# Softmax statistics of a transformer layer: factors on ScalarE with a bias, products on GpSimd, scalings with two multipliers

## Chip, cores and metric

One NeuronCore of a Trainium2 chip runs the whole kernel. The metric is device time in microseconds (us) of one execution; kernels are compared by the median of their runs. PE is TensorE (matmuls), DVE is VectorE, ACT is ScalarE, POOL is GpSimd, and SP issues the DMAs.

## What is computed

One layer, post-norm, on 2048 tokens of width 128, in float32: causal attention with 16 heads of size 64 (keys and values come through a latent projection), a residual sum, a layer norm, a gated feed-forward part whose operands are rounded blockwise to FP4, a second residual sum and a layer norm.

```python
latent_kv = x @ w_kv_down
kv = latent_kv @ w_kv_up                 # k and v, 16 heads of 64
q = (x @ w_q)
att = einsum(q, k) * HEAD_SIZE ** -0.5   # masked to the lower triangle
att = softmax(att, axis=-1)
x = layernorm(x + (att @ v) @ w_out)
h = silu(fp4_linear(x, w_gate)) * fp4_linear(x, w_up)
x = layernorm(x + fp4_linear(h, w_down))
```

## The kernel before

The heads are worked on in 8 pairs, p = 0 to 7; the two heads of a pair lie in the two halves of the partitions. The 2048 query rows form 16 tiles of 128, and two tiles make a group g = 0 to 7. Within a pair the groups come in the order 4, 0, 5, 1, 6, 2, 7, 3 (pair 0 has 0, 1, 4, 5, 2, 3, 6, 7). The keys of a row tile are cut into chunks of 512 columns (c = 0 to 3): groups 0 and 1 have one chunk, groups 2 and 3 two, 4 and 5 three, 6 and 7 four. So six of eight groups have several chunks, 48 groups in all.

A pair goes through these steps. P projects q and k (four steps, each filling two PSUM banks; `pcopy` copies them out on ACT or DVE) and V projects the values. For each group and chunk, S makes the scores of both heads; DVE takes the negated row maximum of the chunk (`max`, line 797), and ACT takes exp of the scores minus that maximum into `probs`, with the row sum of the chunk (`exp`, line 709). Since each chunk has its own maximum, a group of several chunks needs a correction:

- F, on DVE: the least negated maximum over the chunks (line 805) and its difference to each chunk's (`shift`, line 807);
- X, on ACT: exp of `shift` gives `factor`, one instruction (line 716);
- N, on DVE: `factor` times the row sums (820), their total (823), its reciprocal (825), and `scales`, which is `factor` times the reciprocal (827).

A group of one chunk needs only the reciprocal (816). Then `scale`, on POOL (line 641), multiplies every row piece of `probs` in place by its entry of `scales`; a piece has up to 512 columns, and group 7 has 16 such pieces. T transposes the scaled rows on PE (line 1005), `tcopy` copies them out of PSUM (ACT or DVE), M multiplies them by the values (line 1023), `ycopy` copies the result (ACT), O applies the output weights (line 1037), and `add` adds to the residual (DVE, line 898). When a group of the last pair has been added, its layer norm and feed-forward steps follow, mixed with the rest of the attention: `ln0a`, `q0` and `q1` (seven quantising steps each, on DVE), `fin0`, `fin1` and `rs0`, `rs1` on POOL, and so on.

The scores, projections and transposes go through a ring of 7 PSUM banks in the order in which PE uses them; a bank must have been read before PE may fill it again. Every engine works through its own list in order. The lists come from a planner that runs when the kernel is built (`lay_out`): it holds a duration for each step and, at each turn, takes the step with the earliest start, shifted by a number per kind of step (`LEAN`, in nanoseconds) and, where ACT would change its function table, by `HOLD`. An instruction that waits holds up everything behind it on its engine.

SP loads the weights of the next pair as soon as the old ones have been used; the output weights of a pair (`w_op`, one buffer) are loaded after the last O of the pair before.

Of the kernel before, what the change touches and what calls it, by code (L numbers as in the profile page):

```python
# [90 lines left out]
class Step:  # L91
# [13 lines left out]
HOLD = {"PE": 50, "ACT": 0}  # L105
# [3 lines left out]
LEAN = {"ycopy": 150, "S": -300, "pcopy": -300, "turn0": -300, ("pcopy", "DVE"): 200, "e1": -150, "turn1": -75,  # L109
        "P": -75, "silu": -75, "tc0": -75, "sum": -75, "e0": -300, ("tcopy", "DVE"): 200, "max": -150,  # L110
        "vcopy": -75, "F": 300, "add": -150, "down": -300, "X": 75, "prod": 75, "V": 75, "ln0a": 150, "ln1a": 600,
        "ln0b": -75, "M": -75, "q1": 75, "O": -75, "ln1b": -75, "tc1": 150, "up": -75}
# [101 lines left out]
def max_of(it):  # L214

    return ("max",) + (it[:4] if it[0] in BOTH_HEADS else it)


def attention_steps(steps):
# [5 lines left out]
    for p in range(PAIRS):  # L225
# [12 lines left out]
        for g in ORDERS_OF_PAIRS[p]:  # L238
# [21 lines left out]
            if nc > 1:  # L260
                steps[("F", p, g)] = Step(("DVE",), 420, [max_of(e[1:]) for e in exps], 1)
                steps[("X", p, g)] = Step(("ACT",), 130, [("F", p, g)], 0, mode="exp")
                steps[("N", p, g)] = Step(("DVE",), 730, [("X", p, g)] + exps, 1)
            else:
                steps[("N", p, g)] = Step(("DVE",), 160, exps, 1)
# [108 lines left out]
for _e in ORDERS:  # L374
    for _it in ORDERS[_e]:
        if _it[0] == "M" and _it[3] != units_of(_it[2])[-1]:
            continue
        _n = 4 if _it[0] == "scale" else 3 if _it[0] == "N" and n_chunks(_it[2]) > 1 else 0 if _it[0] == "N" else 1
        _counts[_it[0]] = NTH[_it] = _counts.get(_it[0], 0) + _n
        if _it[0] == "N":  # L380
            _counts["scales"] = NTH[("scales",) + _it[1:]] = _counts.get("scales", 0) + 1
# [7 lines left out]
def count(it):  # L389

    return NTH[it]


def block_kernel(nc, x, w_kv_down, w_kv_up, w_q, w_out, w_gate, w_up, w_down, out):
# [3 lines left out]
    with ExitStack() as ctx:  # L398
# [34 lines left out]
        shift = sb("shift", [P, NG, GT, 2, 4])  # L433
        factor = sb("factor", [P, NG, GT, 2, 4])
        scales = sb("scales", [P, NG, GT, 2, 4])
# [45 lines left out]
        wo_loaded = sem("wo_loaded")  # L481
# [9 lines left out]
        shift_ready = sem("shift_ready")  # L491
        factor_ready = sem("factor_ready")
        stat_step = sem("stat_step")
        scales_ready = sem("scales_ready")
# [73 lines left out]
        def _(sp):  # L568
# [7 lines left out]
            def load_o(p):  # L576
                sp.dma_start(w_op[:, :], w_out[bass.ds(p * P, P), :]).then_inc(wo_loaded, 16)
# [13 lines left out]
            load_o(0)  # L591

            wait_filled(sp, ("P", 0) + PROJECTIONS[-1])
            load_qk(1)
            for p in range(1, PAIRS):
# [5 lines left out]
                wait_filled(sp, ("O", p - 1, ORDERS_OF_PAIRS[p - 1][-1]))  # L601
                load_o(p)
# [7 lines left out]
        def _(pool):  # L610
# [23 lines left out]

            def scale_rows(p, g, c):
                pool.wait_ge(scales_ready, count(("scales", p, g)))
# [514 lines left out]
```

## Time and profile before

| | us |
|---|---|
| runs | 914.68, 914.5 (median 914.59) |
| the profiled execution | 914.94 |
| its span, from the first to the last instruction | 913.1 |
| outside the span in that execution | 1.8 |

| engine | busy us | share of the span |
|---|---|---|
| PE | 858.5 | 94% |
| DVE | 695.9 | 76% |
| ACT | 669.5 | 73% |
| POOL | 436.5 | 48% |

Busy time is the time in which an engine works on an instruction, or is blocked inside one; PE's is modelled from the records of pipelined matmuls. A chain of waits is followed back from the last instruction to what released each step, so it tells which engine set the end in a stretch. "Issue" in it is time in which the engine waited for nothing that the profile shows. Numbers like 495.55 are us from the start of the span.

### The profile page before, as it was taken

The numbers are of one execution on the slowest core, as the hardware profiler recorded it, in microseconds if no ns is written. First come the engines' busy times: TensorE is split into PE (matmuls) and PEld (weight loads), VectorE is DVE, ScalarE is ACT, GpSimd is POOL, SyncE is SP. The second block draws the span as 40 slices with busy tenths as digits, with TensorE's granted clock in tenths as the row PEclk, the third lists the DMA queues.
The fourth block names the chain that finished last, engine by engine and source line by source line (L and its number), as shares of the span: only waits on it lengthen the run. The fifth ranks groups of instructions, "written<-read, shape, count | busy, mean of one in ns | idle before, by whom it ended". The sixth has DMA issues, their size and how long they took to land.

```text
span 913.1 us, 25066 instructions
## 1 busy us (share of the span) xinstructions
PE 858.5 (94%) x9993; PEld 555.7 (61%) x9993; DVE 695.9 (76%) x1484; ACT 669.5 (73%) x1911; POOL 436.5 (48%) x720
## 2 busy tenths in 40 slices
PE   7899999989999999989998999999999999998964
PEld 3465666546755666647754676557765766566643
DVE  3898676987698766987589666877587767988884
ACT  3987687857698777867596677977597767996633
POOL 0164834663405941663437342483437540549533
PEclk9999999999999999999999999999999999998986
DMA  3000000000000000000000000000000000000000
GB/s 86 8 5 2 8 2 8 2 8 1 8 2 1 8 2 8 2 6 3 8 1 1 8 2 8 2 8 2 8 2 2 3 1 4 2 2 7 14 1 29
DMA packets 10114, 6.45 MB, mean 7 GB/s; under 512 B 784, under 2 KB 10000, under 8 KB 10000
## 3 DMA queue, kind: packets, MB, share of 16 engines
q1 hardware_dynamic: 10000, 4.85, 1.9%
q8 instruction: 81, 1.33, 0.6%
q14 instruction: 33, 0.27, 0.1%
HBM read 3.75 MB, written 1.05 MB: 5 GB/s over the span
## 4 chain that ended last, share of the span: by engine, by line
PE 84%; DVE 4%; POOL 4%; ACT 4%; issue 3%; DMA 1%; SPq 0%; ACTq 0%; POOLq 0%; DVEq 0%
PE ring L980 27%; PE y_ps L1023 25%; PE ring L1005 15%; PE ring L950 7%; PE ring L1037 3%; PE ring L962 3%; POOL probs L641 3%; ACT probs L709 2%; PE ring L1118 1%; PE ring L1100 1%; DVE negmax L797 1%; PE ring L988 1%; DMA resid<-in_L_attn_x_dram 1%; POOL rstd L646 1%; POOL x_lat L657 1%
## 5 line engine op out<-in xcount | busy, mean ns | idle before, releaser
L641 POOL TENSOR_SCALAR probs<-probs,scales 128x512 f32<-128x512 f32 (+3 forms) x640 | 394.7, 642 | 376.6 <-DVE scales L827 346.3
L709 ACT ACTIVATE probs<-ring,negmax 128x512 f32<-128x512 f32 (+3 forms) x640 | 389.6, 636 | 43.2 <-DVE negmax L797 37.1
L797 DVE TENSOR_REDUCE negmax<-ring 128x1 f32<-128x512 f32 (+3 forms) x576 | 309.3, 604 | 29.6 <-PE ring L980 23.9
L980 PE MATMUL ring<-kT,qT 64*128 64x512 f32 (+3 forms) x1280 | 283.3, 555 | 5.5 <-ACT probs L709 4.1
L1023 PE MATMUL y_ps<-turned,v 128*64 128x256 f32 (+1 forms) x2304 | 259.1, 372 | 0.0
L1023 PEld LDWEIGHTS y_ps<-turned,v 128*64 128x64 f32 x2304 | 158.8, 137 | 76.9 <-issue 6.6
L980 PEld LDWEIGHTS ring<-kT,qT 64*128 64x128 f32 x1280 | 113.7, 186 | 118.2 <-issue 89.7
L785 DVE COPY turned<-ring 128x512 f32<-128x512 f32 (+1 forms) x228 | 139.8, 662 | 59.2 <-PE ring L1005 57.0
L683 ACT COPY turned<-ring 128x512 f32<-128x512 f32 (+1 forms) x348 | 171.0, 579 | 11.5 <-PE ring L1005 10.8
L1005 PE MATMUL ring<-ident,probs 64*128 64x64 f32 x4352 | 160.1, 226 | 10.0 <-issue 5.0
L1005 PEld LDWEIGHTS ring<-ident,probs 64*128 64x128 f32 x4352 | 147.7, 140 | 26.6 <-issue 20.5
L709 ACT ACTIVATION_READ_ACCUMULATOR probs<-ring,negmax 128x1 f32 x640 | 139.7, 218 | 0.0
L756 ACT COPY yT<-y_ps 128x256 f32<-128x256 f32 x64 | 24.8, 388 | 66.0 <-PE y_ps L1023 66.0
L1037 PE MATMUL ring<-w_op,yT 128*64 128x128 f32 x512 | 41.6, 283 | 11.2 <-issue 11.2
L1037 PEld LDWEIGHTS ring<-w_op,yT 128*64 128x64 f32 x512 | 28.3, 137 | 31.2 <-issue 24.3
L794 DVE TENSOR_REDUCE negmax<-ring 128x2 f32<-128x1024 f32 (+3 forms) x32 | 32.3, 1046 | 4.9 <-PE ring L980 4.0
L785 DVE COPY v<-ring 128x512 f32<-128x512 f32 x16 | 11.1, 692 | 32.0 <-PE ring L962 31.7
L950 PE MATMUL ring<-x_lat,w_qp 128*64 128x512 f32 x128 | 33.9, 653 | 0.0
L646 POOL TENSOR_TENSOR rstd<-veps,neg_half 128x2 f32<-128x2 f32 x16 | 12.3, 771 | 40.8 <-DVE veps L874 40.7
L807 DVE TENSOR_TENSOR shift<-lowest,negmax 128x12 f32<-128x12 f32 (+2 forms) x48 | 30.5, 635 | 1.6
L950 PE MATMUL ring<-x_lat,w_kp 128*64 128x512 f32 x128 | 30.9, 602 | 0.0
L962 PE MATMUL ring<-w_vp,x_lat 128*64 128x128 f32 x512 | 30.7, 273 | 0.0
(94 smaller groups left out, 556.5 us busy)
## 6 DMA issues: line engine op xcount, KB each, us to landing
resid<-in_L_attn_x_dram SPq DMA_DIRECT2D x2, 512.0 KB, 4.7
out_dram<-ffn SPq DMA_DIRECT2D x8, 128.0 KB, 1.8
w_qp<-in_L_attn_w_q_dram SPq DMA_DIRECT2D x8, 64.0 KB, 1.9
w_kp<-in_L_attn_w_kv_up_dram SPq DMA_DIRECT2D x8, 64.0 KB, 2.1
w_vp<-in_L_attn_w_kv_up_dram SPq DMA_DIRECT2D x8, 64.0 KB, 2.0
w_op<-in_L_attn_w_out_dram SPq DMA_DIRECT2D x8, 64.0 KB, 1.9
ffn<-in_L_ffn_w_down_dram SPq DMA_DIRECT2D x1, 176.0 KB, 2.9
ffn<-in_L_ffn_w_gate_dram SPq DMA_DIRECT2D x1, 128.0 KB, 3.3
```

The source lines that it names most:

```text
L641: pool.tensor_scalar(row, row, scales[:, g, t, h, c:c + 1], 1.0, ALU.mult, ALU.mult).then_inc(rows_scaled, 1)
L683: return act.copy(to, frm)
L709: act.activation(probs_of[g][:, t, h, a:a + m], banks[bank_of(use, h)][:, 0:m], ACT.Exp, bias=negmax[:, g, t, h, c:c + 1], scale=1.0, accu ...
L785: return dve.tensor_copy(to, frm)
L794: ins = dve.tensor_reduce(negmax[:, g, t, :, c], ring[:, b:b + 2, 0:m], AX.X, ALU.max, negate=True)
L797: ins = dve.tensor_reduce(negmax[:, g, t, h, c:c + 1], banks[bank_of(use, h)][:, 0:m], AX.X, ALU.max, negate=True)
L950: ins = pe.matmul(banks[to[k]][cols, :], lhs[:, cols], rhs[:, a:a + BANK], start=True, stop=True)
L962: ins = pe.matmul(banks[bank_of(it, t // 4)][a:a + HEAD, (t % 4) * P:(t % 4 + 1) * P], latT[:, j * P + a:j * P + a + HEAD], w_vp[:, :], st ...
L980: ins = pe.matmul(into[h][:, 0:m], qT[rows, i * P:(i + 1) * P], kT[rows, a:a + m], start=True, stop=not end)
L1005: ins = pe.transpose(banks[bank_of(it, half)][:, at:at + HEAD], probs_of[g][rows, t, h, j * P:(j + 1) * P], ident[rows, rows])
L1023: ins = pe.matmul(y_ps[h * HEAD:(h + 1) * HEAD, lo:GQ], v[:, j, h * HEAD:(h + 1) * HEAD], turned_of(p, g, u)[:, a:a + GQ - lo], start=(j = ...
L1037: ins = pe.matmul(banks[bank_of(it)][a:a + HEAD, t * P:(t + 1) * P], yT[place % 2][:, t * P + a:t * P + a + HEAD], w_op[:, :], start=True, ...
```

## The change

F keeps only the reduction over the chunks. X now makes the factor directly, exp(lowest − negmax), by the bias operand of ACT: one instruction for each of two row tiles and two heads, four per group where there was one. The product of factors and row sums becomes a step of its own, R, on POOL. N on DVE keeps the total and the reciprocal. The scalings of the rows take two multipliers, the reciprocal and the factor, where the second was the constant 1.0. `scales` and `shift` are gone. `w_op` gets a second buffer, so the weights of pair p+1 are loaded after the last O of pair p−1. The planner's durations for F, X, R and N, its table `LEAN` and its number `HOLD` for ACT are new, which moves steps on all engines.

```diff
-HOLD = {"PE": 50, "ACT": 0}
+HOLD = {"PE": 50, "ACT": -500}
-LEAN = {"ycopy": 150, "S": -300, "pcopy": -300, "turn0": -300, ...
+LEAN = {"ycopy": 75, "S": -300, "pcopy": 600, "turn0": -300, ...
-                steps[("F", p, g)] = Step(("DVE",), 420, ...
-                steps[("X", p, g)] = Step(("ACT",), 130, [("F", p, g)], 0, mode="exp")
-                steps[("N", p, g)] = Step(("DVE",), 730, [("X", p, g)] + exps, 1)
+                steps[("F", p, g)] = Step(("DVE",), 200, ...
+                steps[("X", p, g)] = Step(("ACT",), 850, [("F", p, g)], 0, mode="exp")
+                steps[("R", p, g)] = Step(("POOL",), 300, [("X", p, g)] + exps, 0)
+                steps[("N", p, g)] = Step(("DVE",), 420, [("R", p, g)], 1)
...
-        w_op = sb("w_op", [P, C])
+        w_op = [sb(f"w_op{k}", [P, C]) for k in range(2)]
...
+            def products(p, g):
+                ...
+                pool.wait_ge(factor_ready, count(("X", p, g)))
+                pool.tensor_tensor(rowsum[:, g, :, :, 0:nc_], factor[:, g, :, :, 0:nc_], rowsum[:, g, :, :, 0:nc_],
+                                   ALU.mult).then_inc(product_ready, 1)
...
-                        pool.tensor_scalar(row, row, scales[:, g, t, h, c:c + 1], 1.0, ALU.mult,
+                        by = factor[:, g, t, h, c:c + 1] if n_chunks(g) > 1 else 1.0
+                        pool.tensor_scalar(row, row, inverse[:, g, t, h:h + 1], by, ALU.mult,
                                            ALU.mult).then_inc(rows_scaled, 1)
...
-                act.activation(factor[:, g, :, :, 0:nc_], shift[:, g, :, :, 0:nc_],
-                               ACT.Exp).then_inc(factor_ready, 1)
+                for t in range(GT):
+                    for h in range(2):
+                        ins = act.activation(factor[:, g, t, h, 0:nc_], negmax[:, g, t, h, 0:nc_], ACT.Exp,
+                                             bias=lowest[:, g, t, h:h + 1], scale=-1.0)
+                ins.then_inc(factor_ready, 1)
...
-                dve.tensor_tensor(shift[:, g, :, :, 0:nc_],
-                                  lowest[:, g, :, :].unsqueeze(3).to_broadcast([P, GT, 2, nc_]),
-                                  negmax[:, g, :, :, 0:nc_], ALU.subtract).then_inc(shift_ready, 1)
...
-                dve.tensor_tensor(rowsum[:, g, :, :, 0:nc_], factor[:, g, :, :, 0:nc_], rowsum[:, g, :, :, 0:nc_],
-                                  ALU.mult).then_inc(stat_step, 1)
...
-                dve.tensor_tensor(scales[:, g, :, :, 0:nc_], factor[:, g, :, :, 0:nc_],
-                                  inverse[:, g, :, :].unsqueeze(3).to_broadcast([P, GT, 2, nc_]),
-                                  ALU.mult).then_inc(scales_ready, 1)
+                dve.wait_ge(product_ready, count(("R", p, g)))
+                dve.tensor_reduce(total[:, g, :, :], rowsum[:, g, :, :, 0:n_chunks(g)], AX.X,
+                                  ALU.add).then_inc(total_ready, 1)
```

What the new lists look like is shown at two places. The first is DVE at the end of a middle pair, from the `add` of group 5 to the first scores of the next pair. Before, F and N of group 3 stand together:

```order
L898 TENSOR_TENSOR resid<-ring,resid 128x256
L805 TENSOR_REDUCE lowest<-negmax 128x4
L807 TENSOR_TENSOR shift<-lowest,negmax 128x4x2
L820 TENSOR_TENSOR rowsum<-factor,rowsum 128x4x2
L823 TENSOR_REDUCE total<-rowsum 128x4
L825 RECIPROCAL inverse<-total 128x4
L827 TENSOR_TENSOR scales<-factor,inverse 128x4x2
L884 TENSOR_SCALAR kT<-ring 128x512
```

Now, on DVE from the copies of the next pair's projections on, the total of group 3 comes later:

```order
L888 TENSOR_SCALAR qT<-ring 128x512
L888 TENSOR_SCALAR kT<-ring 128x512
L801 COPY turned<-ring 128x8x64 x5
L801 COPY turned<-ring 128x6x64
L813 TENSOR_REDUCE negmax<-ring 128x1 x6
L830 TENSOR_REDUCE total<-rowsum 128x4
L833 RECIPROCAL inverse<-total 128x4
L813 TENSOR_REDUCE negmax<-ring 128x1 x6
```

The three instructions with two SBUF inputs are gone there, and the total of group 3 has moved behind the first six maxima of the next pair. The second place is PE in pair 0, after the scores of groups 0 and 1. Before, the second half of k is projected at once (w_kp):

```order
L980 MATMUL ring<-kT,qT 128x512 x2
L985 MATMUL ring<-tables_b 128x64 x2
L988 MATMUL ring<-tables_b 128x64 x2
L950 MATMUL ring<-x_lat,w_kp 64x512 x4
L962 MATMUL ring<-w_vp,x_lat 64x128 x16
```

Now the transposes of group 0's scaled rows stand in between:

```order
L984 MATMUL ring<-kT,qT 128x512 x2
L989 MATMUL ring<-tables_b 128x64 x2
L992 MATMUL ring<-tables_b 128x64 x2
L1009 MATMUL ring<-ident,probs 128x64 x12
L954 MATMUL ring<-x_lat,w_kp 64x512 x4
L966 MATMUL ring<-w_vp,x_lat 64x128 x16
```

Those transposes need the four scalings of group 0 on POOL, so the projection behind them does too. From the projections of pair 4 to those of pair 7 the list of PE is the same as before, step for step.

## Rows read from the trace of the kernel before

**Rows 1.** The page: the chain that ended last, by engine

```profile
PE 84%; DVE 4%; POOL 4%; ACT 4%; issue 3%; DMA 1%; SPq 0%; ACTq 0%; POOLq 0%; DVEq 0%
```

**Rows 2.** Windows: from:to, length, then busy us (count) by engine, PEclk, DMA

```profile
85.97:185.72 99.75, 98.80 (x1218) 64.08 (x1216) 74.40 (x162) 75.13 (x218) 60.83 (x101) 1.00 0.02 5
...
392.19:495.44 103.25, 98.91 (x1218) 64.43 (x1216) 79.61 (x162) 76.70 (x224) 48.58 (x81) 1.00 0.02 4
495.44:600.39 104.95, 100.63 (x1218) 64.94 (x1216) 79.60 (x163) 76.71 (x224) 48.56 (x81) 0.98 0.02 4
600.39:699.94 99.55, 98.69 (x1218) 64.31 (x1216) 74.36 (x162) 76.80 (x224) 48.56 (x81) 1.00 0.02 5
...
779.85:873.17 93.32, 85.36 (x865) 57.22 (x862) 80.40 (x192) 70.56 (x176) 56.41 (x83) 0.95 0.02 6
```

**Rows 3.** The chain in order of time: start us, us, what

```profile
198.40 3.56 PE ring L1005 x108
...
403.18 3.56 PE ring L1005 x108
...
508.12 3.56 PE ring L1005 x108
...
607.69 3.55 PE ring L1005 x108
```

**Rows 4.** Timelines by engine: start us, us, instruction, count [idle before <-releaser]

```profile
495.55 6.18 DVE L807 TENSOR_TENSOR shift<-lowest,negmax 128x8 f32<-128x8 f32 x1
...
499.79 1.93 POOL L641 TENSOR_SCALAR probs<-probs,scales 128x384 f32<-128x384 f32 x3
...
502.33 0.66 PE L1037 MATMUL ring<-w_op,yT 128*64 128x128 f32 x8 [3.46 <-issue]
...
600.49 0.38 DVE L807 TENSOR_TENSOR shift<-lowest,negmax 128x8 f32<-128x8 f32 x1
...
599.50 4.71 POOL L641 TENSOR_SCALAR probs<-probs,scales 128x512 f32<-128x512 f32 x7
```

**Rows 5.** DVE lines one by one: count, duration ns min/median/max

```profile
L807 DVE TENSOR_TENSOR shift<-lowest,negmax x48: 168/176/6192, 44.0 to 812.4; 128x12 f32<-128x12 f32 x16, 128x8 f32<-128x8 f32 x16, 128x16 f32<-128x16 f32 x16
...
L805 DVE TENSOR_REDUCE lowest<-negmax x48: 147/160/171, 43.8 to 812.2; 128x4 f32<-128x12 f32 x16, 128x4 f32<-128x8 f32 x16, 128x4 f32<-128x16 f32 x16
...
L825 DVE RECIPROCAL inverse<-total x48: 177/178/179, 48.4 to 818.3; 128x4 f32<-128x4 f32 x48
```

**Rows 6.** Windows after a stop of PE (columns as in rows 2)

```profile
192.62:198.40 5.78, 5.78 (x26) 2.54 (x28) 2.14 (x6) 1.97 (x4) 5.16 (x8) 0.70 0.02 4
```

**Rows 7.** ACT's three neighbouring X late in the span, and its exp on 128 columns

```profile
815.94 0.42 ACT L716 ACTIVATE factor<-shift 128x8 f32<-128x8 f32 x3
...
L709 ACT ACTIVATE probs<-ring,negmax 128x128 f32<-128x128 f32 x64 | 23.4, 383 | 0.3 <-DVE negmax L797 0.3
```

**Rows 8.** POOL: two constants (min/median/max ns); one multiplier from memory (busy us, mean ns)

```profile
L652 POOL TENSOR_SCALAR nbias<-mean_scaled x16: 192/193/837, 779.7 to 909.8; 128x2 f32<-128x2 f32 x16
...
L641 POOL TENSOR_SCALAR probs<-probs,scales 128x512 f32<-128x512 f32 x448 | 306.5, 706 | 346.3 <-DVE scales L827 346.3
...
L641 POOL TENSOR_SCALAR probs<-probs,scales 128x128 f32<-128x128 f32 x64 | 23.4, 379 | 20.8 <-DVE scales L816 20.8
```

**Rows 9.** Timelines of the first pair: DVE, POOL, PE; last the chain's row

```profile
20.28 3.51 DVE L797 TENSOR_REDUCE negmax<-ring 128x1 f32<-128x128 f32 x8
...
23.98 1.64 POOL L641 TENSOR_SCALAR probs<-probs,scales 128x128 f32<-128x128 f32 x4 [20.84 <-DVE scales L816]
...
22.39 1.94 PE L950 MATMUL ring<-x_lat,w_kp 128*64 128x512 f32 x8
...
27.91 12.89 ACT probs L709 x42
```

**Rows 10.** Timeline of DVE: the first six maxima of pair 6

```profile
612.40 2.88 DVE L797 TENSOR_REDUCE negmax<-ring 128x1 f32<-128x512 f32 x6 [0.25 <-PE ring L980]
```

**Rows 11.** Waits of PE between 779.85 and 873.17: us, times, longest

```profile
PE ring L1005 <- POOL probs L641: 4.1, 2, 2.5
```

More of the change, by code:

```diff
@@ L104 @@
 CHANGE = {"PE": 140, "ACT": 1300}
-HOLD = {"PE": 50, "ACT": 0}
+HOLD = {"PE": 50, "ACT": -500}
 TURN, STAY = 55, 25
[L109 to L112, printed above, removed]
+LEAN = {"ycopy": 75, "S": -300, "pcopy": 600, "turn0": -300, ("pcopy", "DVE"): -100, "e1": -75, "turn1": -75,
+        "P": -75, "silu": -75, "tc0": -150, "sum": -75, "e0": -600, ("tcopy", "DVE"): 200, "max": -150, "F": 300,
+        "add": -75, "X": -75, "prod": -75, "ln0a": -1000, "ln1a": -600, "ln0b": -300, "M": -75, "q1": 75,
+        "O": -75, "ln1b": 150, "tc1": -75, "up": -300, "D": 75, "fin0": -300, "fin1": 600, "exp": -75, "R": 600,
+        "scale": -300, "N": 75, "C": 75}
 def feed_forward_steps(steps):
@@ L480, in block_kernel @@
         wv_loaded = sem("wv_loaded")
-        wo_loaded = sem("wo_loaded")
+        wo_loaded = [sem(f"wo_loaded{k}") for k in range(2)]
         ffw_loaded = sem("ffw_loaded")
@@ L591, in _ @@
             load_o(0)
+            load_o(1)
             wait_filled(sp, ("P", 0) + PROJECTIONS[-1])
@@ new lines, in lowest_of_chunks, with inverses @@
+                dve.tensor_reduce(lowest[:, g, :, :], negmax[:, g, :, :, 0:n_chunks(g)], AX.X,
+                                  ALU.min).then_inc(lowest_ready, 1)
+            def inverses(p, g):
+                if n_chunks(g) == 1:
+                    last = [i for i in ORDERS["ACT"] if i[:3] == ("exp", p, g)][-1]
+                    wait_read(dve, ("S",) + last[1:5], last[5])
+                    dve.reciprocal(inverse[:, g, :, :], rowsum[:, g, :, :, 0]).then_inc(inverse_ready, 1)
+                    return
+                dve.wait_ge(product_ready, count(("R", p, g)))
+                dve.tensor_reduce(total[:, g, :, :], rowsum[:, g, :, :, 0:n_chunks(g)], AX.X,
+                                  ALU.add).then_inc(total_ready, 1)
+                dve.wait_ge(total_ready, count(("total", p, g)))
+                dve.reciprocal(inverse[:, g, :, :], total[:, g, :, :]).then_inc(inverse_ready, 1)
@@ L1037, in project_out @@
                         ins = pe.matmul(banks[bank_of(it)][a:a + HEAD, t * P:(t + 1) * P],
-                                        yT[place % 2][:, t * P + a:t * P + a + HEAD], w_op[:, :], start=True, stop=True)
+                                        yT[place % 2][:, t * P + a:t * P + a + HEAD], w_op[p % 2][:, :], start=True, stop=True)
                 ins.then_inc(ring_filled, 1)
```

58 lines of the change are left out of this document (23 added, 35 removed).

## The prediction, made before the changed kernel ran

> **What bounds the kernel now.** I read the chain of waits first: PE is 84% of it [rows 1], so time goes where PE waits or is slow. Then I cut the span at the start of each pair's projections [rows 2]. A middle pair without trouble takes 99.55 us and PE is busy for 98.69 of them; in it nothing else can be the bound, and taking work from DVE, ACT or POOL saves nothing. But two later pairs with the same list of PE take 103.25 and 104.95. The reader is to look for what they have that the other lacks.
>
> The chain in order of time shows it. The stretch from the first projection of a pair to its first transposes is 607.69 − 600.39 = 7.30 us in the good pair. It is 198.40 − 185.72 = 12.68, 403.18 − 392.19 = 10.99 and 508.12 − 495.44 = 12.68 in three others [rows 2, 3]. The timeline of the third names the cause [rows 4]: PE stands for 3.46 us before an O, and `shift` (line 807), eight elements per row, sits in DVE for 6.18 us, from 495.55 to 501.73. POOL's run of scalings ends at 499.79 + 1.93 = 501.72. DVE was held until POOL had nothing left to do. Behind `shift` stand the copies that empty the banks of P, and X with `ycopy` wait for it on ACT; O, and with it PE, stands still until 502.33. The good pair has the same `shift` beside the same scalings and gets through in 0.38 us at 600.49. So it is a matter of phase, but the same three sites would be hit by a program that always runs alike. After the stop, the granted clock averages 0.70 over 5.78 us [rows 6]: part of that stretch is at 1.2 GHz instead of 2.4 GHz, 0.30 × 5.78 = 1.7 us. That is the rest of 12.68 − 7.30 beside the 3.46 and a slower start of O.
>
> **The end of the stalls.** The three stretches exceed the good one by 5.38, 3.69 and 5.38, together **14.45 us**. `shift`, the products and the `scales` instruction are the DVE instructions with two inputs in SBUF, and all three leave DVE. What stays per group is a reduction, a reduction and a reciprocal, each with one input. The first and the last of these never take more than 171 and 179 ns in 48 uses each, some beside POOL's runs, while `shift` goes from 168 to 6192 [rows 5]. So I take the whole 14.45. Its lower bound is zero, if the place and not the form is what is held.
>
> The Trainium skill (SBUF — State Buffer, SBUF: two separate sides) says that VectorE with two SBUF inputs and GpSimd contend for one port pair, which the first to start holds for the whole instruction while the other blocks. By that rule DVE would wait for one scaling at a time; here it waited for 6.18 us, over many of them, so the rule alone gives about 0.7 us per stall, which lies behind PE's projections, and a saving near zero. The measurement decides for the long hold.
>
> **The new waits in a middle pair.** R and N now alternate between POOL and DVE, so I follow the place where this is tightest, the end of a pair. The total of group 7 now stands where F of group 3 stood, behind an `add` that ends when `shift` of the good pair begins, so group 7's 16 scalings start at about 600.8. Seven of them take 4.71 us [rows 4], 0.67 each; 16 take at most 10.8, so R of group 3 is done by about 611.9. DVE asks for it behind the six maxima that end at 612.40 + 2.88 = 615.28 [rows 10]: 3.4 us of slack, and no stall.
>
> The second multiplier is not in this trace. Bounds: nothing, or a whole fixed part again. A scaling with one multiplier from memory takes 706 ns on 512 columns and 379 on 128 [rows 8], so 0.85 per column and a fixed part of 379 − 128 × 0.85 = 270 ns. One of two columns with two constants takes 192 at least. So one operand from memory costs about 80 ns, which I take; 270, the whole fixed part again, is the upper bound. With 80 ns the 16 scalings take 1.3 us more, and 2.1 us of slack are left. POOL, busy for 48.56 of 99.55 us, has room. Cost: **0**.
>
> X is four instructions for one. Three in a row took 0.42 us [rows 7], a step of 0.11 each. A bias from memory may lengthen it: exp on 128 columns with such a bias takes 383 ns, against 0.42 − 2 × 0.10 = 0.20 or so for one X. So the new step lies between 0.11 and 0.11 + 0.18 = 0.29; I take 0.15, near the lower end, since most of the 0.18 must be the 120 columns more. Four take 0.7 us, 0.5 more per group, 3 us per pair. ACT is busy for 76.80 of 99.55, and the places where X now stands (behind the last exp of a group) are ones where ACT then waited for PE or DVE. Cost in a middle pair: 0, and 0.3 us per pair if that cover fails.
>
> The Trainium skill (ScalarE: Activation LUTs, What ACT_TABLE_LOAD costs) gives 280 ns for an activation with a bias pointer and an overlap of 93. By it four take about 0.85 us, 0.65 more per group; with that the first pair's term below would be 1.5 instead of 1.2.
>
> **The first pair.** Here PE is not the bound: the chain follows ACT's exps for 12.89 us from 27.91 on [rows 9]. What delays their start, or adds to ACT among them, is paid in full. PE's new list puts the transposes of group 0 ahead of the second half of P, which started at 22.39. They need group 0's four scalings, 1.64 us on POOL, and these the reciprocal. The reciprocal stood behind eight maxima that end at 23.79; it now stands behind six, about 1.2 earlier (two of about 0.6). So the scalings end near 22.7 + 1.7 = 24.4, the transposes near 24.8, and P starts 2.4 us late. A copy that frees a bank for the last scores now also stands behind that reciprocal: 0.4 more. P, V and the scores of group 4 follow, so ACT's run starts **2.8** late (bounds 0, if the exps find work elsewhere, and 3.5). Then X of groups 4 and 5, eight instructions of 0.15, stands between the exps: **1.2** (0.9 to 2.3). From 50 us on PE is the bound and carries the delay along. Sum +4.0.
>
> **The end.** From 779.85 to the last `add` at 873.17 DVE is busy for 80.40 of 93.32 us and PE for 85.36 at a clock of 0.95 [rows 2]: both nearly full, so a new order can gain or lose but not much. DVE loses three instructions of 0.17 to 0.18 in each of four groups: −2.2. POOL's scalings of the last three groups, 32, are waited for by PE for 4.1 us [rows 11]; at 80 ns more each they take 2.6 longer, of which I charge half, +1.3. The reordered feed-forward steps I take at 0, between −8 and +6: the gain is bounded by the idle time of DVE, 12.9, of which chains of dependent steps keep a part. Sum −0.9.
>
> The second buffer of `w_op` moves a load that nobody waits for in the chain: 0. The load still comes ahead of its use; nothing on SP's queue behind it is waited for.
>
> **Sum.** 914.94 − 14.45 + 4.0 − 0.9 = 903.6 for an execution like the profiled one; the median of the runs is 0.35 lower, so **903 us**.
>
> **Rivals.**
> - *The hold stays* (A). If what is held is any DVE instruction at that place, the minimum's reduction now takes it. For it: the hold comes and goes with phase, at 6.18 or 0.38 us with the same instruction. Against it: the maximum of 171 ns in rows 5. The 14.45 stay, and the +4.0 and −0.9 are paid: 914.6 + 3.1 = 918, slower than before.
> - *The end gains* (B). If the new order recovers half of DVE's idle time there, −6.5, and PE's waits for POOL go too, −4.1 with the +1.3 unpaid: about 891. For it: PE lost clock and waited in that stretch. Against it: the last group's chain is as long as before.
> - *The second multiplier is dear* (C). Over 3.4 / 16 = 0.21 us per scaling DVE waits for R at the end of every pair. At the upper bound, 0.27, it is (16 × 0.27 − 3.4) × 7 = 6.4, and at the end 32 × 0.27 = 8.6 instead of 1.3: 903 + 13.7 = 917. Against it: the 80 ns from rows 8.
> - *The cover of X fails* (D), 0.3 per pair and more in the first: 906 to 908; inside the forecast's own range.
>
> **Chances.** Forecast with D 0.60 (its own range 897 to 909), B 0.22 (887 to 897), A 0.10, C 0.08. The range reaches down to 890 and up to 914, which leaves out a part of B, and A and C. A measurement of this kernel tells about 2%, 18.3 us, from no change: faster means under 896.3, slower over 932.9. Under 896.3 lies most of B and little else: 0.20. Over 932.9 C would need 0.4 us per scaling: 0.02. The rest, 0.78, is within 2%.
>
> **What would show it.** Right: no DVE instruction of the statistics over 0.3 us; every middle pair near 99.55 and 7.30 from P to T; no clock below 1.0 at the pairs' starts; P's second half in pair 0 about 2.8 us later, and the first pair 4 us longer; a scaling of 512 columns at about 0.78 us. Wrong: a held reduction at those places (A), totals that wait for POOL (C), the stretch behind pair 7's projections much shorter than before (B), or a first pair that costs nothing.

## The result, and the profile after

The changed kernel takes 913.44 us (median of 43 runs, 911.71 to 916.18). The kernel before, timed beside it, takes 918.32 (42 runs, 907.62 to 928.32). The ratio is 0.997, 95% interval 0.9956 to 0.9984: a gain of 0.3%, where 903 us and 1.3% were forecast. That ratio leaves out runs more than 1.5% above the fastest of their kernel, which here are runs of before; the plain medians give 0.995.

The two kernels scatter differently. In the six sessions of this study the kernel before ran between 898.2 and 929.0 us, with medians of 902.05, 910.26, 913.48, 918.32, 922.93 and 924.28, while the changed kernel came out at 913.44 and, in another session, 913.47. So the change gains something beside three of these medians and nothing beside the other three. Experiments are compared below with the changed kernel's 913.4. It was timed in two sessions only; in two others, variants of it whose edit changed nothing came out at 913.2 and 913.4, so it seems to stand there as well.

The profiled execution took 913.49 us, its span is 911.6. From the page, busy times and the chain by engine (before: [rows 1]):

```profile
PE 857.2 (94%) x9993; PEld 554.4 (61%) x9993; DVE 651.3 (71%) x1350; ACT 694.2 (76%) x2043; POOL 487.8 (54%) x768
...
PE 82%; ACT 6%; DVE 5%; POOL 4%; issue 2%; DMA 1%; SPq 0%; ACTq 0%; POOLq 0%; DVEq 0%
```

DVE lost 45 us of work, ACT gained 25 and POOL 51, and PE is still the bound. The windows of the changed kernel, cut at the first projection of each pair (columns as in [rows 2]; the last one reaches from pair 7's first projection to the end):

```profile
9.43:91.21 81.78, 75.48 (x681) 41.35 (x682) 60.81 (x125) 66.00 (x209) 34.24 (x56) 0.96 0.02 4
...
91.21:191.95 100.74, 98.95 (x1220) 64.17 (x1218) 70.19 (x143) 77.66 (x231) 58.83 (x92) 1.00 0.02 5
191.95:293.68 101.73, 100.73 (x1246) 65.33 (x1244) 76.09 (x156) 84.13 (x252) 49.55 (x73) 1.00 0.02 4
...
592.44:691.89 99.45, 98.59 (x1220) 64.23 (x1218) 70.91 (x146) 79.48 (x240) 55.44 (x86) 1.00 0.02 5
...
691.89:911.60 219.71, 184.19 (x1996) 123.78 (x1992) 161.10 (x346) 146.05 (x395) 113.08 (x175) 0.92 0.02 6
```

The kernel before with the same cuts, first and last section:

```profile
9.86:85.80 75.94, 72.25 (x682) 39.69 (x683) 64.86 (x141) 62.16 (x191) 24.68 (x43) 1.00 0.02 4
...
699.77:913.10 213.33, 184.42 (x1996) 125.26 (x1992) 161.69 (x362) 142.95 (x379) 103.68 (x162) 0.92 0.02 7
```

Pairs 1 to 6 took 699.77 − 85.80 = 613.97 us and now take 691.89 − 91.21 = 600.68: 13.3 saved. The first pair pays back 81.78 − 75.94 = 5.8, the last section 219.71 − 213.33 = 6.4. The first projection comes 0.4 earlier, and −13.3 + 5.8 + 6.4 − 0.4 = −1.5, the difference of the spans. These sections come from one trace of each kernel. Three questions follow: what ended the stalls, what made the end long, and what made the first pair long.

### The profile page after: what moved, and what is told of

Same layout as the page of the kernel before. It is cut to its first block, busy times and chain, and to the rows that moved or that the text cites. A ratio compares the mean times of both kernels' runs of the same rounds, so it can differ in the third digit from the quotient of the medians.

```text
span 911.6 us, 25110 instructions
## 1 busy us (share of the span) xinstructions
PE 857.2 (94%) x9993; PEld 554.4 (61%) x9993; DVE 651.3 (71%) x1350; ACT 694.2 (76%) x2043; POOL 487.8 (54%) x768
## 4 chain that ended last, share of the span: by engine, by line
PE 82%; ACT 6%; DVE 5%; POOL 4%; issue 2%; DMA 1%; SPq 0%; ACTq 0%; POOLq 0%; DVEq 0%
PE ring L984 25%; PE y_ps L1027 24%; PE ring L1009 15%; PE ring L954 7%; ACT probs L722 4%; PE ring L1041 3%; PE ring L966 3%; POOL probs L652 3%; PE ring L1104 2%; PE ring L1122 1%; DVE negmax L813 1%; PE ring L1112 1%; PE ring L992 1%; DVE stats L873 1%; POOL rstd L657 1%
## 5 line engine op out<-in xcount | busy, mean ns | idle before, releaser
L652 POOL TENSOR_SCALAR probs<-probs,inverse,factor 128x512 f32<-128x512 f32 (+3 forms) x576 | 404.5, 720 | 69.3 <-DVE inverse L833 69.3
L984 PE MATMUL ring<-kT,qT 64*128 64x512 f32 (+3 forms) x1280 | 286.4, 559 | 8.1 <-ACT probs L722 3.2
L801 DVE COPY turned<-ring 128x512 f32<-128x512 f32 (+1 forms) x237 | 144.5, 658 | 54.9 <-PE ring L1009 52.9
L696 ACT COPY turned<-ring 128x512 f32<-128x512 f32 (+1 forms) x339 | 165.8, 580 | 15.3 <-PE ring L1009 14.6
L642 POOL TENSOR_TENSOR rowsum<-factor,rowsum 128x12 f32<-128x12 f32 (+2 forms) x48 | 10.3, 215 | 228.5 <-ACT factor L731 228.5
L652 POOL TENSOR_SCALAR probs<-probs,inverse 128x128 f32<-128x128 f32 (+3 forms) x64 | 32.8, 530 | 22.2 <-DVE inverse L827 21.9
L830 DVE TENSOR_REDUCE total<-rowsum 128x4 f32<-128x12 f32 (+2 forms) x48 | 7.7, 159 | 50.5 <-POOL rowsum L642 50.5
L731 ACT ACTIVATE factor<-negmax,lowest 128x3 f32<-128x3 f32 (+2 forms) x192 | 41.2, 327 | 0.3 <-DVE lowest L820 0.3
L902 DVE TENSOR_TENSOR resid<-ring,resid 128x256 f32<-128x256 f32 x64 | 26.7, 416 | 9.4 <-PE ring L1041 8.8
```

The source lines that it names most:

```text
L652: pool.tensor_scalar(row, row, inverse[:, g, t, h:h + 1], by, ALU.mult, ALU.mult).then_inc(rows_scaled, 1)
L696: return act.copy(to, frm)
L731: ins = act.activation(factor[:, g, t, h, 0:nc_], negmax[:, g, t, h, 0:nc_], ACT.Exp, bias=lowest[:, g, t, h:h + 1], scale=-1.0)
L801: return dve.tensor_copy(to, frm)
L984: ins = pe.matmul(into[h][:, 0:m], qT[rows, i * P:(i + 1) * P], kT[rows, a:a + m], start=True, stop=not end)
```

## Experiments on the stalls

The statistics on DVE in the changed kernel, instruction by instruction (count: min/median/max ns; before: [rows 5]):

```profile
L820 DVE TENSOR_REDUCE lowest<-negmax x48: 129/158/171, 44.4 to 818.1; 128x4 f32<-128x12 f32 x16, 128x4 f32<-128x8 f32 x16, 128x4 f32<-128x16 f32 x16
...
L830 DVE TENSOR_REDUCE total<-rowsum x48: 129/160/172, 48.7 to 824.0; 128x4 f32<-128x12 f32 x16, 128x4 f32<-128x8 f32 x16, 128x4 f32<-128x16 f32 x16
...
L833 DVE RECIPROCAL inverse<-total x48: 177/178/180, 48.9 to 824.2; 128x4 f32<-128x4 f32 x48
```

Nothing is held, and the stretch from projection to transposes is 7.4 us in every pair but one (8.3). But is it the form of the instruction or its place?

**The kernel before once more** (no edit).

> The kernel before once more, unchanged, for a second trace of it. If the hold of the shift instruction is a matter of phase that differs from execution to execution, the stretches from projection to transposes that were 12.68, 10.99 and 12.68 us lie at other pairs or in another number, and the rest is 7.3 to 7.4 us. If the program always runs alike, the same three pairs show the same three lengths within 0.1 us.

This execution took 916.04 us. The timeline of its DVE around three pairs' ends, and PE's at the last of them:

```profile
186.35 6.15 DVE L807 TENSOR_TENSOR shift<-lowest,negmax 128x8 f32<-128x8 f32 x1
...
492.25 6.15 DVE L807 TENSOR_TENSOR shift<-lowest,negmax 128x8 f32<-128x8 f32 x1
...
697.68 6.15 DVE L807 TENSOR_TENSOR shift<-lowest,negmax 128x8 f32<-128x8 f32 x1
...
704.43 0.33 PE L1037 MATMUL ring<-w_op,yT 128*64 128x128 f32 x2 [3.42 <-issue]
```

The holds lie at pairs 2, 5 and 7; in the first trace they lay at pairs 2, 4 and 5 [rows 2, 3]. So they are not the same in every execution. They made their stretches 3.6 to 6.3 us longer; at that price none to six of them would cover 898 to 929 us. An execution at either end was not traced, so that count stays an estimate. Nor is it chance alone: in one session all seven runs lay between 918 and 929 us, in another six of seven between 898 and 902.3. What lasts through a session and sets this was not found.

**`shift` in another form, on the lists of before:**

```diff
-                dve.tensor_tensor(shift[:, g, :, :, 0:nc_],
-                                  lowest[:, g, :, :].unsqueeze(3).to_broadcast([P, GT, 2, nc_]),
-                                  negmax[:, g, :, :, 0:nc_], ALU.subtract).then_inc(shift_ready, 1)
+                for t in range(GT):
+                    for h in range(2):
+                        ins = dve.tensor_scalar(shift[:, g, t, h, 0:nc_], negmax[:, g, t, h, 0:nc_], -1.0,
+                                                lowest[:, g, t, h:h + 1], ALU.mult, ALU.add)
+                ins.then_inc(shift_ready, 1)
```

> The kernel before with one part changed: shift is made by four DVE instructions with one tensor input and a multiplier-like scalar from memory (negmax times -1 plus lowest), one for each row tile and head, in place of one instruction with two tensor inputs. Lists, products and scales stay. Theory of the form (two tensor inputs in SBUF are what is held): no DVE instruction of line 807 over 0.8 us, the stretches from projection to transposes 7.3 to 8 us in every pair, and a time of about 900 us (913.1 - 14.45 + 1.8 outside the span), unless a product takes the hold over. Rival (the place is held, or a scalar from memory counts as a second input): one of the four stands for 3 to 12 us and the time stays at 912 to 925.

914.99 us (911.24 to 926.51), before in that session 922.93, ratio 0.989 (0.982 to 0.996). At a pair's end, DVE and POOL:

```profile
495.74 2.51 DVE L809 TENSOR_SCALAR shift<-negmax,lowest 128x2 f32<-128x2 f32 x4
...
494.86 4.72 POOL L641 TENSOR_SCALAR probs<-probs,scales 128x512 f32<-128x512 f32 x7
```

Here the four instructions advance by about 0.67 us each, which is POOL's step (4.72 / 7): each seems to wait for one scaling to end, and 47 of the 192 take over 0.6 us. The long hold is gone and the stretches are 7.4 to 7.6 us, as the theory of the form had it, but middle pairs take 101.2 us, one instruction takes 1.40, and the 900 us did not come. So one tensor input does not keep an instruction free of POOL; it changes how it waits.

**`shift` moved to ACT as a bias, on the lists of before:**

```diff
-                dve.wait_ge(lowest_ready, count(("F", p, g)))
-                dve.tensor_tensor(shift[:, g, :, :, 0:nc_],
...
-                act.activation(factor[:, g, :, :, 0:nc_], shift[:, g, :, :, 0:nc_],
-                               ACT.Exp).then_inc(factor_ready, 1)
+                for t in range(GT):
+                    for h in range(2):
+                        ins = act.activation(factor[:, g, t, h, 0:nc_], negmax[:, g, t, h, 0:nc_], ACT.Exp,
+                                             bias=lowest[:, g, t, h:h + 1], scale=-1.0)
```

> The kernel before with one part of the change alone: shift is gone from DVE and the factors come from ACT with a bias, four instructions per group. Products, scales, scalings and all lists stay as before. Theory of the form: with the held instruction gone from the pairs' ends, the stretches from projection to transposes are 7.3 to 8 us, save where a product (two inputs, the next on DVE) is held for some us as once before (2.23 us); time 902 to 910. Rival (only the new order keeps DVE clear of POOL's run): the product takes the hold over, 5 to 6 us at three or so pairs, time 914 to 922.

906.75 us (904.40 to 908.55). The kernel before ran at 902.05 in that session, so this is no gain over it there: the ratio is 1.007 (1.004 to 1.010). The rival's hold came, yet not its price. DVE, ACT and PE at one pair's end:

```profile
494.59 4.43 DVE L819 TENSOR_TENSOR rowsum<-factor,rowsum 128x8 f32<-128x8 f32 x1 [1.80 <-ACT factor L718]
...
493.61 0.88 ACT L718 ACTIVATE factor<-negmax,lowest 128x2 f32<-128x2 f32 x4
494.35 0.39 ACT L759 COPY yT<-y_ps 128x256 f32<-128x256 f32 x1
...
500.33 0.37 PE L1004 MATMUL ring<-ident,probs 64*128 64x64 f32 x5 [0.31 <-issue]
```

The product is now held for 4.43 us at five pairs' ends, but PE waits 0.31 us only, and no stretch exceeds 7.8 us: `ycopy` no longer stands on ACT behind an X that waits for the held instruction, so O runs in time. So most of what a hold cost in the kernel before seems to be the queue behind it, over two engines, and not the hold itself.

**The old `shift` put back into the changed kernel**, its result unread, behind the reduction of F:

```diff
+                dve.wait_ge(lowest_ready, count(("F", p, g)))
+                dve.tensor_tensor(shift[:, g, :, :, 0:n_chunks(g)],
+                                  lowest[:, g, :, :].unsqueeze(3).to_broadcast([P, GT, 2, n_chunks(g)]),
+                                  negmax[:, g, :, :, 0:n_chunks(g)], ALU.subtract)
```

and, in a kernel of its own, a control with one input there:

```diff
+                dve.tensor_scalar(shift[:, g, :, :, 0:n_chunks(g)], negmax[:, g, :, :, 0:n_chunks(g)],
+                                  -1.0, 1.0, ALU.mult, ALU.mult)
```

> The changed kernel with one instruction added on DVE behind each reduction of F: the old shift (lowest minus negmax, two tensor inputs in SBUF), whose result nobody reads. Theory of the form: at the pairs' ends it starts beside POOL's 16 scalings (11.8 us) and is held there at some of them, 0.4 us where it gets through and up to 11.8 us where it doesn't; PE stands and its clock falls behind that, and the time rises by 5 us or more over 913.4. Rival (the new order alone removed the stalls): no such instruction over 0.8 us and the time within 1 us of 913.4.

> The control to the run with the old shift added: at the same place an instruction of the same shape with one tensor input and two constants, whose result nobody reads. Theory of the form: none of these 48 instructions over 0.3 us, time 913 to 915. Rival (any further DVE instruction at that place is held or costs): holds of several us here too, and the same rise as with two inputs.

913.24 and 912.50 us: no rise, so the expectation of my theory missed. The added `shift`, all 48 of them:

```profile
L824 DVE TENSOR_TENSOR shift<-lowest,negmax x48: 167/172/782, 45.6 to 819.6; 128x12 f32<-128x12 f32 x16, 128x8 f32<-128x8 f32 x16, 128x16 f32<-128x16 f32 x16
```

Its timeline, and POOL's:

```profile
395.34 0.17 DVE L824 TENSOR_TENSOR shift<-lowest,negmax 128x8 f32<-128x8 f32 x1
...
395.37 0.80 POOL L653 TENSOR_SCALAR probs<-probs,inverse,factor 128x512 f32<-128x512 f32 x1 [1.63 <-DVE inverse L838]
```

In the new lists the total of group 7 stands directly ahead of F of group 3, so POOL's run starts behind `shift` (395.37 after 395.34) and not some 4 us ahead of it. In the kernel before, eight maxima and an `add` lay between the two: N of group 7 ended at 488.97 and `shift` of group 3 began at 495.55. The control has a hold of its own, where DVE works beside POOL's product of the weights:

```profile
284.92 0.75 DVE L823 TENSOR_SCALAR shift<-negmax 128x8 f32<-128x8 f32 x1
...
284.86 0.79 POOL L669 TENSOR_TENSOR ffn<-ffn 128x352 f32<-128x352 f32 x1 [18.34 <-DVE ffn L867]
```

**All old operations on the new lists**: `shift`, products and `scales` on DVE, one X, one multiplier, and POOL's step R left empty. The edit restores the removed lines of the change in all pairs; only the lists stay.

> The changed kernel's lists on every engine, with the old operations in all pairs: shift, products and scales on DVE with two inputs, one X, one multiplier. Theory that the lists alone clear the middle pairs: no DVE instruction of the statistics over 1 us at the pairs' ends, stretches from projection to transposes 7.4 us, the end near 216 us, time 907 to 911. Theory that the operations are needed: shift or a product is held for 4 to 6 us at three or more pairs and the time is above 914.

906.85 us (906.59 to 907.96, 10 runs), before in that session 910.26, ratio 0.998 (0.995 to 1.001). Its `shift`, that of one pair's end beside POOL's run, and the window of a middle pair:

```profile
L846 DVE TENSOR_TENSOR shift<-lowest,negmax x48: 167/174/782, 46.4 to 814.1; 128x12 f32<-128x12 f32 x16, 128x8 f32<-128x8 f32 x16, 128x16 f32<-128x16 f32 x16
```
```profile
391.63 0.18 DVE L846 TENSOR_TENSOR shift<-lowest,negmax 128x8 f32<-128x8 f32 x1
...
391.61 10.49 POOL L662 TENSOR_SCALAR probs<-probs,scales 128x512 f32<-128x512 f32 x16 [3.42 <-DVE scales L873]
```
```profile
490.13:589.60 99.47, 98.61 (x1220) 64.25 (x1218) 73.81 (x164) 75.85 (x222) 48.44 (x80) 1.00 0.02 5
```

Here `shift` and POOL's run start within 0.02 us of each other, and it is not held. With the old operations the new lists give the same middle pair, and none of the ten runs shows the price of a hold. So the order is enough to end the long hold, and the operations are not needed for it. The whole kernel is 6.6 us faster than with the new operations: in the traces the first two pairs are 2.6 us shorter (179.92 after 182.52) and the last section 3.7 (216.00 after 219.71). On the lists of before, the bias alone had ended most of that price as well, so the order is one way and not the only one. Which of the planner's numbers moves N of group 7 was not tried.

## Experiments on the end

**Old numbers in the last pair and the feed-forward part**, new operations; then old operations there too:

```diff
-            lean = LEAN.get(it[0], 0)
+            was = it[0] in FEED or it[0] in PAIRED and it[1] == LAST
+            LEAN, HELD = (LEAN_OLD, HOLD_OLD) if was else (LEAN_NEW, HOLD)
+            lean = LEAN.get(it[0], 0)
```

In every kernel with old numbers, the second half of turn1 also waits for the down step of the group before, so that a buffer is not refilled early.

> The changed kernel, with the old LEAN and HOLD for the steps of the last pair and of the feed-forward part, the new operations kept everywhere. In the changed kernel the stretch from the last pair's first projection to the end is 219.72 us, before it was 213.38. Theory of the order: the new numbers cost those 6.3 us, so the stretch comes back to 213 to 215 us and the time to about 907.5. Rival (the operations cost them: X of 0.86 us per group on ACT, products in POOL's queue, 83 ns more per scaling): the stretch stays at 218 us or more and the time at 912 or more.

> The changed kernel, with the old operations and the old numbers in the last pair (shift on DVE, one X, products and scales on DVE, one multiplier) and old numbers in the feed-forward part; pairs 0 to 6 keep the new operations and numbers. Both theories of the end (order or operations) expect the last stretch at 213 to 214.5 us, and a time of about 907: only here is the difference of 6.3 us undone in both ways. If it stays above 217, what comes before the last pair causes it.

920.53 and 906.25 us: with the new operations the old numbers make the end longer still, so the theory of the order missed. **Old operations in the last pair on the new lists**, all and each of the three alone.

The removed lines come back under a condition, as here for the multiplier (BACK is the last pair):

```diff
+                        if p == BACK and n_chunks(g) > 1:
+                            pool.tensor_scalar(row, row, scales[:, g, t, h, c:c + 1], 1.0, ALU.mult,
+                                               ALU.mult).then_inc(rows_scaled, 1)
+                            continue
```

> The changed kernel with its own lists on every engine, but in the last pair the old operations: shift on DVE and one X per group, products and scales on DVE, one multiplier. So far the last stretch is 219.72 us with new operations and new numbers, 225.56 with new operations and old numbers, 211.37 with old operations and old numbers. Theory 1 (the operations cost it, on any list): with the old ones the stretch falls to 213 to 215 us on the new lists too, time about 907. Theory 2 (the new lists are what is long; they only fit the new operations better than the old lists do): the stretch stays at 218 to 220 us, time 912 to 914.

> The changed kernel with its lists, but in the last pair the products are made on DVE ahead of the total, not on POOL. If products that queue on POOL behind scalings and layer norm steps are what makes the end long, the last stretch falls from 219.7 by 3 us or more; if X or the lists are, it stays within 1 us.

> The changed kernel with its lists, but in the last pair shift is made on DVE and the factors by one X per group instead of four with a bias (0.25 us on ACT instead of 0.86). If ACT's time for the factors makes the end long, the last stretch falls from 219.7 by 2 us or more (seven groups of 0.6 us, most of them beside other work, make 4.2 at most); if POOL or the lists do, it stays within 1 us.

> The changed kernel with its lists, but in the last pair scales is made on DVE and the scalings take one multiplier (692 ns on 512 columns instead of 775). The last three groups have 32 scalings, so POOL is 2.7 us shorter there. If POOL's scalings set the end, the last stretch falls from 219.7 by 1.5 to 2.7 us, less 0.2 us per group on DVE; if not, it stays within 1 us.

The last section of each, from the windows: `last_old`, `mixed_last`, `end_old_operations`, `end_one_multiplier`, one fence for each kernel:

```profile
693.02:918.58 225.56, 184.61 (x1996) 126.16 (x1992) 160.33 (x349) 142.43 (x392) 117.26 (x175) 0.91 0.02 6
```
```profile
693.04:904.41 211.37, 182.38 (x1996) 124.08 (x1992) 161.52 (x362) 143.09 (x381) 109.41 (x169) 0.94 0.02 6
```
```profile
692.68:909.04 216.36, 183.13 (x1996) 123.39 (x1992) 164.61 (x364) 142.14 (x377) 105.26 (x169) 0.92 0.02 6
```
```profile
692.97:908.67 215.70, 183.51 (x1996) 124.17 (x1992) 162.09 (x352) 146.31 (x395) 106.94 (x175) 0.93 0.02 6
```

| last section, us (median of the kernel) | new lists | old numbers |
|---|---|---|
| new operations | 219.71 (913.44) | 225.56 (920.53) |
| old operations | 216.36 (910.72) | 211.37 (906.25) |

Products on DVE (914.35) and one X (913.23) change nothing by their medians; their traced sections, 218.2, are what the changed kernel showed in its second trace (218.1). One multiplier alone (910.44) gives the whole 3 us that all old operations give. Its price is in the groups by shape of the changed kernel: busy us, mean ns of one (before: [rows 8]).

```profile
L652 POOL TENSOR_SCALAR probs<-probs,inverse,factor 128x512 f32<-128x512 f32 x432 | 327.6, 775 | 69.3 <-DVE inverse L833 69.3
...
L652 POOL TENSOR_SCALAR probs<-probs,inverse,factor 128x128 f32<-128x128 f32 x48 | 21.1, 450 | 0.0
...
L652 POOL TENSOR_SCALAR probs<-probs,inverse 128x512 f32<-128x512 f32 x16 | 10.9, 692 | 0.0
...
L652 POOL TENSOR_SCALAR probs<-probs,inverse 128x128 f32<-128x128 f32 x16 | 5.7, 366 | 19.0 <-DVE inverse L827 19.0
```

A second multiplier costs 775 − 692 = 83 and 450 − 366 = 84 ns; beside `all_old_operations`, where the same scalings take one multiplier and 697 and 372 ns, it is 78. From 78 us into the section on, POOL makes 48 scalings with two multipliers, 48 × 0.083 = 4.0 us, mixed with layer norm steps that wait in its queue: 3 of the 4 are paid. The other 4.5 (910.72 − 906.25) is the order, which is worse for the old operations and 7.1 better for the new ones than the old numbers. Its size is rough: the two medians are of different sessions, and with old operations and old numbers the section came out between 210.0 and 213.9 us in four traces, so by the sections it is 2.5 to 6.3. That it costs something stands, as 216.0 is the least that old operations showed on the new lists. Which step of the order costs it was not tried.

## Experiments on the first pair

**Old numbers in pair 0** with new operations (the condition above with `it[1] == 0` and without FEED), and **old operations in pair 0** on the new lists.

> The changed kernel with the old LEAN and HOLD for pair 0, new operations everywhere. The first pair takes 81.8 us after the change, and 76.25 with old operations and old numbers. Theory of the order: the transposes of group 0 ahead of the second half of P cost most of it, so the first pair comes to 77 to 79 us and the time to about 910. Rival (the operations, X among ACT's exps and products that wait on POOL): it stays at 80 us or more.

> The changed kernel with all its lists, but old operations in pair 0 (shift on DVE and one X, products and scales on DVE, one multiplier). Theory of the order: the first pair stays above 79.5 us (81.8 less the 1.2 to 1.7 us of X between the exps). Rival (operations): it comes down to 76 to 78 us.

913.43 and 910.65 us. The windows of pairs 0 and 1 together, since `first_old` moves its loss into pair 1, whose stretch to the transposes becomes 15.7 us: `first_old`, then `first_old_operations`.

```profile
9.81:192.46 182.65, 172.56 (x1897) 104.47 (x1898) 131.48 (x268) 143.39 (x440) 92.95 (x147) 1.00 0.02 4
```
```profile
10.21:188.96 178.75, 171.86 (x1898) 104.22 (x1898) 134.47 (x286) 139.64 (x422) 86.09 (x141) 1.00 0.02 4
```

The changed kernel has 191.95 − 9.43 = 182.52, before 185.55 − 9.86 = 175.69. So old numbers alone save nothing, old operations save 3.8 (2.8 by the medians), and both together (the mixed kernel, below) 182.52 − 175.85 = 6.7: the operations cost 3.8 on the new lists, and once they are gone the order costs 2.9. How, is seen in the changed kernel. PE's projection in the timeline, and ACT's run of exps in the chain (before: [rows 9]):

```profile
24.45 1.94 PE L954 MATMUL ring<-x_lat,w_kp 128*64 128x512 f32 x8
```
```profile
29.97 16.91 ACT probs L722 x56
46.88 1.47 ACT factor L731 x8
```

PE behind it in the timeline, and the windows of that time:

```profile
49.12 0.90 PE L1009 MATMUL ring<-ident,probs 64*128 64x64 f32 x12 [1.77 <-issue]
50.29 3.36 PE L984 MATMUL ring<-kT,qT 64*128 64x512 f32 x8 [0.27 <-ACT probs L722]
```
```profile
48.00:51.00 3.00, 1.61 (x14) 1.28 (x16) 2.02 (x6) 3.00 (x14) 1.77 (x3) 0.62 0.03 5
51.00:54.00 3.00, 3.00 (x14) 1.51 (x12) 1.58 (x4) 1.46 (x6) 3.00 (x5) 0.50 0.01 3
```

Eight X take 1.47 us on the chain, and PE, which had waited 1.77 us, then runs at a granted clock of 0.62 and 0.50, the 1.2 GHz level for most of it. The next window (54 to 57 us) is at 0.74, so 0.38 × 3 + 0.50 × 3 + 0.26 × 3 = 3.4 us of full clock are lost there. In the second trace of the changed kernel the same windows are at 0.91, 0.52 and 1.00, a loss of 1.7 us, and its first pair is 80.92, 0.9 shorter. With old operations in pair 0 all of them are at 1.00. How much of the 3.8 is X and how much the clock stays open: in `end_one_multiplier`, whose pair 0 is that of the changed kernel, the loss is 1.7 us too (1.00, 0.66 and 0.77) and the first pair takes 82.06.

## A version that keeps both

**Old operations and numbers in pairs 0 and 7 and the feed-forward part, new ones in pairs 1 to 6** (the conditions above with `it[1] in (0, LAST)`), and **its lists with old operations in all pairs**. Then the changed and the mixed kernel in one session.

> As the run with the old last pair, and pair 0 with its old operations and numbers as well, so that only pairs 1 to 6 have the new ones. The first pair took 81.79 us after the change and 75.94 before, the last stretch 219.72 and 213.38. If those two sections are what gives the gain away, the first pair takes 76 us, pairs 1 to 6 about 600 us, the last stretch 213.5, and the time is about 913.4 - 5.8 - 6.3 = 901. Rival: what the first pair saves is paid in pairs 1 to 3, where the changed kernel already takes 4 us more than three times 99.45, or a hold comes back beside the old shift of pair 0 or 7: 904 to 909.

> The lists of the mixed kernel (old numbers in the first and last pair, new ones between), with the old operations in all pairs. If the lists alone clear the middle pairs, pairs 1 to 6 take what they took in the mixed kernel (99.43 to 101.7 us) and the time is 897 to 899. If the operations are needed, holds of 4 to 6 us come back and the time is 903 or more.

> The changed kernel, unchanged, timed beside the mixed one on one chip. It has no held instruction, so it should stand at 912 to 915 us wherever the kernel before stands between 898 and 928.

> The mixed kernel once more (old operations and numbers in pairs 0 and 7 and the feed-forward part, new ones in pairs 1 to 6), beside the changed kernel. If the first and last sections are what the change gives away, 897 to 902 us, 12 to 16 below the changed kernel in the same call, and not above the fastest runs of the kernel before by more than 1 us.

| kernel | median us (range) | before in that session | ratio, 95% interval |
|---|---|---|---|
| mixed | 897.88 (897.15 to 902.13) | 902.05 | 0.998, 0.995 to 1.001 |
| mixed, old operations | 899.41 (898.70 to 900.42) | 910.26 | 0.989, 0.983 to 0.995 |
| changed, again | 913.47 (911.98 to 915.79) | 924.28 | 0.986, 0.982 to 0.990 |
| mixed, again | 898.51 (898.14 to 899.00) | 924.28 | 0.970, 0.966 to 0.974 |

Windows of the mixed kernel, pairs 0 and 1 and the last section:

```profile
10.35:186.20 175.85, 171.26 (x1897) 103.72 (x1898) 135.83 (x286) 139.74 (x422) 86.08 (x141) 1.00 0.02 4
686.08:896.10 210.02, 182.49 (x1996) 124.43 (x1992) 160.45 (x362) 142.91 (x381) 109.30 (x169) 0.93 0.02 7
```

It is 15 us under the changed kernel, as fast as the fastest runs of before (898.2), and with far less scatter. So it gains 3% where the kernel before stands at 924 us, and nothing clear where that stands at 902. The new operations in its middle pairs are within 1.5 us of the old ones there.

## Why the prediction missed

The forecast's terms make −11.35 us, the traces −1.5. Of the 9.9 between them the end is 7.3 (+6.4 for −0.9), the first pair 1.8 (+5.8 for +4.0) and pairs 1 to 6 are 1.2; the first projection's 0.4 goes the other way. So the step that failed is the price of the end, with that of the first pair behind it, and the cause named for the saving turned out not to be needed for it.

- **The base.** That "the same three sites would be hit by a program that always runs alike" was taken for this program, and it does not run alike: the second trace has other sites, and the kernel before runs from 898 to 929 us. A saving of three holds was set against one execution; in one without holds there is none to end.
- **The end of the stalls, −14.45.** The size held: the three stretches are back at 7.4 us (the prediction's 7.30 and 12.68 are 7.4 and 12.78 from the first projection itself, with the same differences), and pairs 1 to 6 are 13.3 us shorter in the trace, since pair 1 gives 1.0 back (100.74 after 99.75). The cause is weaker than told: the whole 14.45 was put down to the form, with "the place and not the form" as the lower bound, but the new order ends the hold with the old operations too. Whether the new operations together would end it on the lists of before was not tried; the bias alone left a product held there, at little cost. So luck has a part in the size: the planner's numbers moved the place along with the form. The prediction itself worked out that POOL's run would start at about 600.8, where `shift` had started at 600.49, and did not see that this alone ends the hold.
- **The new waits in a middle pair, 0.** Right for pair 6: 99.45 us, with the two-multiplier scaling at 83 ns more where 80 were taken. Rivals A, B and C did not come; D's cover failed, but in the first pair alone.
- **X.** 41.2 us over 48 groups (192 instructions) are 0.86 per group; 0.7 was taken, "near the lower end". The estimate from the Trainium skill (ScalarE: Activation LUTs, What ACT_TABLE_LOAD costs), 0.85, was right.
- **The first pair, +4.0.** Over pairs 0 and 1 it is 182.52 − 175.69 = +6.8. The order's 2.8 was near: PE's second half of P and ACT's run of exps each start 2.5 later after the pair's first projection (24.45 − 9.43 against 22.39 − 9.86, and 29.97 − 9.43 against 27.91 − 9.86), and the order costs 2.9 on the old operations. The operations' 1.2 was mis-sized, 3.8: X took 1.47, and the fall of PE's clock behind a wait was not in the sum at all.
- **The end, −0.9.** +6.4, the largest miss. The second multiplier was charged with 1.3 for 32 scalings, half hidden; it costs 3, over 48. The new order there was put at 0, "between −8 and +6", and costs some 4.5 with the old operations. The 2.2 for fewer instructions on DVE are not to be seen: with products or `shift` back on DVE the time stays the same (914.35 and 913.23). That these two costs come to more than 6.4 fits the section with old operations and old numbers, 211.37, which is 2.0 under that of before.
- **The second buffer of the output weights, 0.** Not tried by itself.

## What to carry to other kernels

When an instruction is held by a neighbour engine, look first at what starts when, and move one of the two in the list, before the instruction is rewritten; then undo the rewriting on the new list and see whether it still pays. A gain in the steady part of a kernel is given back where other engines are the bound: price each new operation in the first and the last section by itself, with every use of it counted. And take several traces of the kernel before, when its stalls depend on a coincidence.

## What was not expected of the hardware

The same instruction beside the same run of scalings gets through in 0.38 us or sits for 6.15 until POOL's run has ended, and which of the two differs between executions of one program. The Trainium skill (SBUF — State Buffer, SBUF: two separate sides) says that GpSimd and a VectorE instruction with two SBUF inputs, or in a mode that uses both ports, exclude each other for one whole instruction. The `shift` that starts 0.03 us ahead of POOL agrees with that, and so do the four instructions with a scalar from memory (0.67 us each, one scaling), if they run in such a mode, which no run here shows. The hold of 6.15 us over ten scalings does not, nor does the product of `bias_only`, which sat until POOL's run of scalings ended (both at 499.0); the cause of these is open. The reductions and reciprocals of the statistics were never held, in any trace: at most 0.18 us.
